# A graph network of two layers on one core: who marks and who checks the early tiles, and how x lies in memory

**Profiler page.** The page is one execution under the profiler, slowest core; times in us unless marked ns, Lnnn a source line. Parts: engine busy times, 40 slices in busy tenths (PEclk is TensorE's granted clock), DMA queues, the critical chain, the costliest instruction groups (busy, mean ns, idle before and its releaser), DMA issues.

```text
span 1467.3 us, 18073 instructions
## 1 busy us (share of the span) xinstructions
PE 1390.1 (95%) x6598; PEld 651.3 (44%) x6598; DVE 964.8 (66%) x2271; ACT 628.5 (43%) x751; POOL 34.3 (2%) x30
## 2 busy tenths in 40 slices
PE   1577999999999999999999999999999999999998
PEld 0233444444444444444444444445444444444444
DVE  5999999999988877777767577778333333333331
ACT  4888887888777676575572022222000000000000
POOL 0100000000000000000000011010000000000000
PEclk9889999999999999999999999999999999999999
DMA  8789999999999888788871012121100000000000
GB/s 293 271 338 400 408 407 403 402 403 407 414 393 349 352 343 346 307 339 319 324 285 67 23 51 64 59 65 36 37 22 15 15 24 21 15 22 22 15 15 23
DMA packets 77164, 297.70 MB, mean 203 GB/s; under 512 B 5648, under 2 KB 38928, under 8 KB 44304
## 3 DMA queue, kind: packets, MB, share of 16 engines
q1 hardware_dynamic: 58304, 284.71, 49.7%
q10 hardware_dynamic: 18768, 11.80, 2.5%
HBM read 284.69 MB, written 11.80 MB: 202 GB/s over the span
## 4 chain that ended last, share of the span: by engine, by line
PE 79%; DVE 9%; DMA 8%; issue 2%; ACT 2%; SPq 0%; POOL 0%; DVEq 0%; ACTq 0%
PE acc_ps L553 20%; PE acc_ps L552 20%; PE acc_ps L493 10%; PE acc_ps L494 10%; DMA ring<-adj 8%; PE early_ps L466 6%; PE early_ps L465 6%; PE z_ps L448 3%; DVE marks L790 3%; PE kept_ps L474 2%; PE kept_ps L475 2%; ACT unused L661 1%; DVE count_a L825 1%; DVE stats L769 1%; ACT node_b L622 1%
## 5 line engine op out<-in xcount | busy, mean ns | idle before, releaser
L661 ACT ACTIVATE unused<-ring 128x2048 uint8<-128x2048 uint32 x256 | 488.6, 1909 | 112.7 <-DMA ring<-adj 100.4
L493 PE MATMUL acc_ps<-marks,node_a 128*128 128x512 fp8e4 x1024 | 394.7, 385 | 69.6 <-DVE node_a L783 48.9
L494 PE MATMUL acc_ps<-marks,node_a 128*128 128x512 fp8e4 x1024 | 394.4, 385 | 1.7 <-issue 1.7
L553 PE MATMUL acc_ps<-ring,node_a 128*128 128x512 fp8e4 x1024 | 388.1, 379 | 0.0
L552 PE MATMUL acc_ps<-ring,node_a 128*128 128x512 fp8e4 x1024 | 388.1, 379 | 0.0
L790 DVE TENSOR_SCALAR marks<-ring 128x2048 uint8<-128x2048 f32 x256 | 314.7, 1229 | 71.1 <-DMA ring<-adj 43.1
L317 DVE TENSOR_SCALAR ring<-bits 128x256 uint32<-128x256 uint32 (+1 forms) x784 | 160.4, 280 | 239.9 <-PE acc_ps L553 239.8
L493 PEld LDWEIGHTS acc_ps<-marks,node_a 128*128 128x128 f16 x1024 | 101.4, 99 | 208.0 <-issue 95.2
L702 ACT ACTIVATE nT<-acc_ps 128x512 f32<-128x512 f32 x16 | 9.6, 598 | 423.7 <-PE acc_ps L553 423.7
L465 PE MATMUL early_ps<-marks,node_b 128*128 128x512 fp8e4 x416 | 157.7, 379 | 0.0
L466 PE MATMUL early_ps<-marks,node_b 128*128 128x512 fp8e5 x416 | 157.7, 379 | 0.0
(11 more groups left out here) (111 smaller groups left out, 919.1 us busy)
## 6 DMA issues: line engine op xcount, KB each, us to landing
ring<-adj SPq DMA_DIRECT2D x256, 1024.0 KB, 7.4
xch<-x SPq DMA_DIRECT2D x16, 256.0 KB, 2.8
xn_scratch<-xnew ACTq DMA_DIRECT2D x16, 256.0 KB, 2.3
xch<-xn_scratch SPq DMA_DIRECT2D x16, 256.0 KB, 2.8
out<-xnew ACTq DMA_DIRECT2D x16, 256.0 KB, 2.3
part_scratch<-stage ACTq DMA_DIRECT2D x13, 256.0 KB, 4.9
marks<-part_scratch SPq DMA_DIRECT2D x13, 256.0 KB, 3.0
b_sb<-b SPq DMA_DIRECT2D x2, 64.0 KB, 7.8
```

The lines of the kernel that those rows point to most:

```text
L493: nc.tensor.matmul(acc_ps[c % 2][:, :], hi_of(node_a16, j), byte, start=(j == 0), stop=False)
L494: last = nc.tensor.matmul(acc_ps[c % 2][:, :], lo_of(node_a16, j), byte, start=False, stop=(j == NB - 1))
L553: last = nc.tensor.matmul(into[:, :], lo_of(node, j), byte.bitcast(low), start=False, stop=closes)
L661: nc.scalar.activation(unused[:, :], slot(g).bitcast(U32), ACT.Sign, accum_out=nz_count[:, g:g + 1]).then_inc(counted, 1)
```

**Timings so far.**

| what | value |
|---|---|
| median time of three runs | 1471.1 us |
| the profiled execution's time, and its span in the profile | 1469.2 us, 1467.3 us |
| granted clock of TensorE, mean | 0.988 |
| busy PE / DVE / ACT / POOL | 1390.1 / 964.8 / 628.5 / 34.3 us |
| mean of one Sign of a tile on ACT (L661, 256 of them) | 1909 ns |
| mean of one mark of a tile on DVE (L790, 256 of them) | 1229 ns |
| mean of one ReLU of `make_h` on ACT (L622, 64 of them, up to 300 us) | 479 ns, 25.3 us busy in all |
| all 16 DMA engines: bytes, mean rate over the span | 297.70 MB, 203 GB/s |
| DMA packets, and those under 2 KB | 77164, 38928 |

**Computes.**

```python
h = relu(layernorm(x))
x1 = swish((adj @ h) @ W0 + b0)
x2 = swish((adj @ x1) @ W0 + b0)
x = x + x2
h = relu(layernorm(x))
a_hat = adj + eye(8192)
d = sum(a_hat, axis=1) ** -0.5
x = x + ((a_hat * d[:, None] * d[None, :]) @ h) @ W1.T + b1
```

**Modification.**

1. `x`, the scratch copy of x and the output lie with the partition first, so that one partition's rows are next to each other in memory (the host puts x in this order and turns the output back). The weights are loaded from ACT's queue, and x's third part is asked for ahead of tile 2.
2. The 16 tiles of column 0 are not checked by Sign in the first pass. ACT marks 10 of them, every second tile of column 1 and every fourth of columns 2 to 4, 30 tiles in all; DVE marks the rest. The 20 later ones of these 30 have no Sign in the first pass either.
3. The 36 tiles without Sign (`LATE`) are loaded again in the third pass, three in a step, into two slots that lie over the marks. ACT does their Sign and DVE counts their ones (`late_check`). `compare_counts` compares these tile by tile and stands later, in step 13 of the third pass instead of step 3.
4. DVE takes the first two norms of x ahead of the loop, and the third at tile 2.

```diff
@@ -58,6 +58,27 @@
 COUNT_STEPS = 11
 
 
+ACT_MARKED = [0, 1, 2, 3, 4, 5, 7, 9, 11, 13] + [TC + i for i in range(1, TC, 2)] + [g for g in range(2 * TC, 5 * TC) if g % 4 == 3]
+LATE = list(range(TC)) + ACT_MARKED[10:]
+LATE_STEP = 3
+H_BEFORE = {1: (0, 1), 4: (2,), 5: (3,), 6: (4,), 8: (5,), 10: (6,), 12: (7,)}
+
+
+def marked_upto(g):
+    return sum(h not in ACT_MARKED for h in range(g + 1))
+
+
+def act_marked_upto(g):
+    return sum(h in ACT_MARKED for h in range(g + 1))
+
+
+def signed_upto(g):
+    return sum(h not in LATE for h in range(g + 1))
+
+
+SIGNED = signed_upto(NC * TC - 1)
+
+
 SUMS_OUT_AFTER = 2
 PROJECT_AFTER = 4
 BIAS_AFTER = 7
...
@@ -181,8 +200,8 @@
 def program(nc, x, adj, w0, b0, w1t, b1, out):
 
     adj_t = adj.rearrange("(t p) n -> t p n", p=P)
-    x_v = x.rearrange("(j p) d -> p j d", p=P)
-    out_v = out.rearrange("(j p) d -> p j d", p=P)
+    x_v = x.rearrange("p (j d) -> p j d", d=D)
+    out_v = out.rearrange("p (j d) -> p j d", d=D)
     ctx = ExitStack()
     with ctx:
...
@@ -194,10 +213,10 @@
         def sem(name):
             return ctx.enter_context(nc.semaphore(name))
 
-        xn_dram = nc.dram_tensor("xn_scratch", [N, D], F32, kind="Internal").ap()
+        xn_dram = nc.dram_tensor("xn_scratch", [P, NB * D], F32, kind="Internal").ap()
         part_dram = nc.dram_tensor("part_scratch", [(NC - KEPT) * P, CW], F32, kind="Internal").ap()
         part_v = part_dram.rearrange("(c p) n -> c p n", p=P)
-        xn_v = xn_dram.rearrange("(j p) d -> p j d", p=P)
+        xn_v = xn_dram.rearrange("p (j d) -> p j d", d=D)
 
         node_a = sb("node_a", [P, NB * D])
         node_b = sb("node_b", [P, NB * D])
...
@@ -240,6 +260,7 @@
         count_a, count_b = sb("count_a", [P, 2 * CW], U32), sb("count_b", [P, 2 * CW], U32)
 
         pack4, pack2 = xnew[:, :].bitcast(U32), xch[:, 0:CW].bitcast(U32)
+        late_junk = count_a[:, 0:TILE // 4].bitcast(U8)
         wsq, bound, wtmp = stage[:, 0:D], stage[:, D:2 * D], stage[:, 2 * D:3 * D]
         parts_in = marks[:, :].bitcast(F32)
         degacc, own = parts_in[:, 0:2 * CW], parts_in[:, 2 * CW:4 * CW]
@@ -255,6 +276,7 @@
         G = GeneralSignals(sem)
         x_in = [sem(f"x_in{u}") for u in range(len(NORM_PARTS))]
         w_in = sem("w_in")
+        act_marked, late_in, late_counted, late_ones = sem("act_marked"), [sem("late_in0"), sem("late_in1")], sem("late_counted"), sem("late_ones")
         tile_in = [sem(f"tile_in{s}") for s in range(RING)]
         ones_set, ident_zero, ident_set, ident8_set, row_zero = (
             sem("ones_set"), sem("ident_zero"), sem("ident_set"), sem("ident8_set"), sem("row_zero"))
@@ -312,6 +334,9 @@
             q = PART_RANK[n] % PART_SLOTS
             return parts_in[:, q * CW:(q + 1) * CW]
 
+        def late_slot(e):
+            return parts_in[:, (e % 2) * TILE:(e % 2 + 1) * TILE]
+
         def unpack_bit(dst, src, k):
             shift = ALU.logical_shift_left if BIT[k] < MARK_BIT else ALU.logical_shift_right
             return nc.vector.tensor_scalar(dst, src, abs(MARK_BIT - BIT[k]), MARK_WORD, shift, ALU.bitwise_and)
...
@@ -343,18 +368,19 @@
 
             load_x(0, NORM_PARTS[0], x_in[0])
             load_tile(0)
-            sp.dma_start(w_sb[:, 0:D], w0).then_inc(w_in, 16)
-            sp.dma_start(w_sb[:, D:2 * D], w1t).then_inc(w_in, 16)
-            sp.dma_start(b_sb[:, 0:D], b0.to_broadcast([P, D])).then_inc(w_in, 16)
-            sp.dma_start(b_sb[:, D:2 * D], b1.to_broadcast([P, D])).then_inc(w_in, 16)
             load_x(NORM_PARTS[0], NORM_PARTS[1], x_in[1])
             load_tile(1)
+            load_x(NORM_PARTS[0] + NORM_PARTS[1], NORM_PARTS[2], x_in[2])
             load_tile(2)
-            load_x(NORM_PARTS[0] + NORM_PARTS[1], NORM_PARTS[2], x_in[2])
             load_tile(3)
             for g in range(RING, NC * TC):
-                sp.wait_ge(marked, g - RING + 1)
-                sp.wait_ge(counted, g - RING + 1)
+                had = g - RING
+                if had in ACT_MARKED:
+                    sp.wait_ge(act_marked, act_marked_upto(had))
+                else:
+                    sp.wait_ge(marked, marked_upto(had))
+                if had not in LATE:
+                    sp.wait_ge(counted, signed_upto(had))
                 load_tile(g)
 
 
@@ -373,15 +399,23 @@
                     sp.dma_start(part_slot(n), part_v[n - KEPT, :, :]).then_inc(part_in[PART_RANK[n] % PART_SLOTS], 16)
 
 
-            for n in range(NC):
-                par = n % 2
-                if n < 2:
-                    sp.wait_ge(xn_ready, NC - 1 + n)
-                    sp.wait_ge(xn_out[0], 16 * NC // 2)
-                    sp.wait_ge(xn_out[1], 16 * NC // 2)
-                else:
-                    sp.wait_ge(out_ready, n - 1)
-                sp.dma_start(b3(half(xch, par)), xn_v[:, n * CB:(n + 1) * CB, :]).then_inc(xch_in[par], 16)
+            def load_node(n):
+                sp.dma_start(b3(half(xch, n % 2)), xn_v[:, n * CB:(n + 1) * CB, :]).then_inc(xch_in[n % 2], 16)
+
+            for n in range(2):
+                sp.wait_ge(xn_ready, NC - 1 + n)
+                sp.wait_ge(xn_out[0], 16 * NC // 2)
+                sp.wait_ge(xn_out[1], 16 * NC // 2)
+                load_node(n)
+            sp.wait_ge(nT_ready, 2 * NC)
+            for n in range(NC - 2):
+                for e in range(n * LATE_STEP, min((n + 1) * LATE_STEP, len(LATE))):
+                    if e >= 2:
+                        sp.wait_ge(late_counted, e - 1)
+                        sp.wait_ge(late_ones, e - 1)
+                    sp.dma_start(late_slot(e), adj_t[LATE[e], :, :]).then_inc(late_in[e % 2], 16)
+                sp.wait_ge(out_ready, n + 1)
+                load_node(n + 2)
 
             def general():
                 for q in range(4):
...
@@ -484,7 +518,10 @@
                     g = c * TC + i
                     if c == 0 and i % 2 == 0:
                         pe.wait_ge(h_ready, i // 2 + 1)
-                    pe.wait_ge(marked, g + 1)
+                    if g in ACT_MARKED:
+                        pe.wait_ge(act_marked, act_marked_upto(g))
+                    else:
+                        pe.wait_ge(marked, marked_upto(g))
                     settle()
                     m = mark_tile(g)
                     for q in range(TB):
...
@@ -528,7 +565,7 @@
                 first_of_step, last_of_step = m == FIRST_PIECE[k], m + 1 == FIRST_PIECE[k + 1]
                 into = kept_ps[n] if second and n < KEPT else acc_ps[k % 2]
                 node, low = (node_b16, E5) if second else (node_a16, E4)
-                if k == NC + 6 and first_of_step:
+                if k == NC + 14 and first_of_step:
                     pe.wait_ge(differ_ready, 1)
                     nc.tensor.matmul(differ_ps, ones[:, :], flag_f[:, :], start=True, stop=True).then_inc(differ_sum, 1)
                 pe.wait_ge(unpacked, m + 1)
...
@@ -615,6 +652,18 @@
 
         @block.scalar
         def _(act):
+            act.dma_start(w_sb[:, 0:D], w0).then_inc(w_in, 16)
+            act.dma_start(w_sb[:, D:2 * D], w1t).then_inc(w_in, 16)
+            act.dma_start(b_sb[:, 0:D], b0.to_broadcast([P, D])).then_inc(w_in, 16)
+            act.dma_start(b_sb[:, D:2 * D], b1.to_broadcast([P, D])).then_inc(w_in, 16)
+
+            def act_mark(g):
+                act.wait_ge(tile_in[g % RING], 16 * (g // RING + 1))
+                if g >= MARK_RING:
+                    act.wait_ge(tile_mm, g - MARK_RING + 1)
+                    act.wait_ge(pack4_ready, (g - MARK_RING) // GT + 1)
+                nc.scalar.mul(mark_tile(g), slot(g), MARK).then_inc(act_marked, 1)
+
             def make_h(part):
                 first = part * H_PART
                 act.wait_ge(ln_ready, 1 + [sum(NORM_PARTS[:q + 1]) > first for q in range(len(NORM_PARTS))].index(True))
@@ -650,16 +699,16 @@
             for c in range(NC):
                 for i in range(TC):
                     g = c * TC + i
-                    if c == 0 and i == 2:
-                        make_h(0)
-                        make_h(1)
-                    if c == 0 and i % 2 == 0 and 4 <= i < NB // H_PART * 2:
-                        make_h(i // 2)
-                    act.wait_ge(tile_in[g % RING], 16 * (g // RING + 1))
-                    if g > 0:
-                        act.wait_ge(counted, g)
-                    nc.scalar.activation(unused[:, :], slot(g).bitcast(U32), ACT.Sign,
-                                         accum_out=nz_count[:, g:g + 1]).then_inc(counted, 1)
+                    if g in ACT_MARKED:
+                        act_mark(g)
+                    for part in H_BEFORE.get(g + 1, ()):
+                        make_h(part)
+                    if g not in LATE:
+                        act.wait_ge(tile_in[g % RING], 16 * (g // RING + 1))
+                        if signed_upto(g) > 1:
+                            act.wait_ge(counted, signed_upto(g) - 1)
```

(59 more changed lines are left out.)

**Effect.** New time over old: 0.9843, so faster.

The kernel after took 1447.6 us, the median of four runs between 1446.16 and 1448.19, beside 1470.6 us for the kernel before on the same chip. The ratio is 0.9843, with a 95% interval from 0.9826 to 0.986: 23.0 us less. In the profile the span went from 1467.3 to 1444.3 us.

The account below looks back on a forecast made before the run. The prediction took the stream of tiles to hold PE back early, with PE full from 300 us: a shortfall of 22.6 plus 3.9 us, 26 at most, 22 taken; 1471 - 22 = 1449 us, 8 in 10 between 1439 and 1461.

Parts of the forecast that it names:

- shortfall of the stream: Head of the first pass: DMA below 407 GB/s in 0:60 and 80:100, 26 us at most, 22 taken.
- 22.6 us counted for the first 60 us: First pass, 0:60: the stream at 279, 312 and 170 GB/s falls 9.2 MB short, 22.6 us at 407 GB/s.
- 3.9 us counted for 80 to 100 us: First pass, 80:100: the stream at 328 GB/s against 407 adds 3.9 us.
- Column 0 was reckoned to end near 60 us: First pass: ACT's 25 us of ReLU and 19 us of marks from about 9 us on, instead of near 84.
- long packets of x: Head of the first pass: x comes in long packets, ahead of more tiles; no size of its own.
- ACT's marks in columns 1 to 4: First pass: ACT marks instead of checking, about even for ACT and a relief for DVE; no size given.
- The 36 late checks: Where DVE waits 239.8 us for PE and ACT is idle: three in a step of 27 us fit.
- The danger named: Late checks block DVE in order: unpacking 3 us late in 12 steps, 36 us back, 1485 us; slower 0.08.
- nearly always busy from about 150 us on: First pass: PE held back only early; full from 300 us, so time won at the head reaches the end.

**Why the prediction was right.**

The main cause: in the first 120 us the stream of tiles from memory runs at 377 GB/s instead of 306, because tiles of column 0 leave their four slots after one reader, ACT shares the marks, and x comes in long packets. With only the checks of column 0 put back into the first pass, all of the gain was gone (1471.3 us). Over the first 300 us PE passes from waiting for tiles now and then to being full, and it is full from there on, so the 9.5 MB that it is ahead at 320 us (23.4 us at 407 GB/s) come out at the end: 1470.6 us became 1447.6 us.

- The bound was read from the right stage. The forecast took the shortfall of the stream in the first 100 us as the most that could be won, 26 us, and expected 22; 23.0 were measured. That the stream is the bound was tested by itself: 2 MB more in column 3, 5.2 us at the full rate, cost 6.0 us. That 22 met 23.0 is in part luck, for the parts lie otherwise. Of the 22.6 us counted for the first 60 us, 7.0 MB or 17.2 us came back, and of the 3.9 us counted for 80 to 100 us, 1.4. Stretches that the forecast left out brought the rest: 3.6 us at 100 to 120 us (351 GB/s became 425) and 2.5 us from 120 to 320 us (405 became 410), less 1.2 us at 60 to 80 us (394 became 370).
- Column 0 was reckoned to end near 60 us by adding up ACT's ReLU (25 us) and its ten marks (19 us). It ended there: some 116 of its 128 matmuls were done by 60 us, where some 114 were done by 80 us before the change. But the forecast added up ACT's work alone. DVE's chain is as long: its last mark of column 0 is done at 60.9 us, ACT's at 56.9. So the place was right, and that one engine's sum gave it was in part luck. The two halves of the step, no checks and ten marks on ACT, are needed together. With the Signs put back beside ACT's marks the kernel took 1471.3 us, all of the gain gone. With the Signs left out and nothing else changed the kernel before took 1464.3 us. With all marks of column 0 on DVE but everything else of the change, 1457.5 us.
- The long packets of x were counted as part of the stream's shortfall. They are worth 5.9 us where the ring runs (1453.5 us without them), and 1.8 us alone in the kernel before, where the stream still falls to 165 GB/s at 40 to 60 us. The forecast gave no share to each part, and such shares do not add up.
- ACT's marks in columns 1 to 4 were called about even for ACT and a relief for DVE. They bring 2.9 us (1450.5 us without them), hardly more than the measurement can tell.
- The 36 late checks were expected to fit in the third pass. They do: with them left out the kernel took 1448.6 us. The danger named, DVE held up in order so that unpacking comes late, is real. With six checks in a step instead of three the kernel took 1463.5 us, and PE waited up to 7.0 us for unpacked tiles. With three, PE waits 1.2 us in all after 320 us.
- One step held but says less than it seems to: PE was said to be nearly always busy from about 150 us on, and full from 300 us. In the profile after it is at 46.8 of 50 us in 150 to 200 us, still waiting now and then for tiles, and 2 MB more at 145 us cost their full length. So a PE that is nearly always busy was not yet the bound. That it is full from 300 us on was right, and what the stream had won by then reached the end.
- One stall was not named: 18 chained steps of DVE in column 1 ahead of a mark, where the stream falls to 177 GB/s for 8 us. It stood in the kernel before too (91.4 to 96.9 us) and stayed. Spread over six tiles, they give 1444.1 us, the fastest time here.

**What to carry to other kernels.**

Where a ring feeds the whole kernel, read the rate of the transfers stretch by stretch, and take the gap to their full rate, summed up to where the stream runs full, as the most that can be won there. A slot is free when its last reader is done, so moving one reader's work (a check) to a stage where its engine idles can be worth more than a faster instruction. Several stalls that follow one another hide each other: a part tested alone may show little (1.8 us) and be worth three times that once the others are gone.

**What the runs showed of the hardware.**

Small instructions of DVE that overlap one of POOL took several times their length. DVE's and POOL's timelines of the kernel after:

```profile
16.30 1.02 DVE L174 TENSOR_TENSOR tmp<-stats 128x16 f32<-128x16 f32 x1
17.35 0.17 DVE L175 SCALAR_TENSOR_TENSOR tmp<-tmp 128x16 f32<-128x16 f32 x1
```

```profile
16.24 1.04 POOL L448 TENSOR_SCALAR node_a<-node_b 128x1024 f16<-128x1024 f32 x1 [14.76 <-ACT node_b L671]
```

The same step (L174) took 0.19 us at 9.40 us, with POOL idle; here it began 0.06 us behind POOL's and ended with it. The Trainium skill, page "SBUF — State Buffer", section "SBUF: two separate sides", states that DVE with two inputs in SBUF and a GpSimd instruction that reads SBUF share a pair of ports under an exclusive lock held for the whole instruction; the trace agrees for this step.

A count that accumulates costs more on DVE: the late count of a tile of 128 x 2048 takes 2285 ns (L1096), a mark of a tile of the same shape without a sum 1226 ns (L846).

After a long wait PE started slowly here. PE took up work at 80.6 us after 7.4 us without any. Windows of the kernel after, at full speed and then behind that wait:

```profile
60.00:64.00 4.00, 4.00 (x19) 1.69 (x19) 3.93 (x5) 2.00 (x2) 0.00 (x0) 1.00 1.01 428
...
80.00:84.00 4.00, 3.43 (x9) 1.42 (x10) 3.93 (x7) 1.01 (x1) 0.00 (x0) 0.50 0.61 203
```

The granted clock is 0.50 there, the lower of the two levels (1.2 GHz): 9 matmuls in 3.43 us, where 19 were done in 4.00. At full speed 9 matmuls take 1.9 us, so this start cost some 1.5 us on top of the wait. PE's busy time over the whole kernel fell from 1390.1 to 1384.3 us with the same 6598 matmuls, and its mean granted clock rose from 0.988 to 0.994.
